# Reordered batch boundaries in two attention stages of an audio-tower kernel

## The chip, the cores and the metric

The kernel runs on one core of a Trainium2 chip. The metric is the device time of one execution in microseconds (us), as the median of several runs.

## What is computed

The input is 16 batches of 256 tokens with 192 features. Four residual blocks follow one another:

```python
h = tok(x)                      # keep the 179 tokens with the highest score, per batch
h = h + additive_attention(layernorm(h))   # 12 heads of 16, score = sum(tanh(q_t + k_s) * ws), softmax
h = h + quantised_ffn(layernorm(h))        # 768 hidden, gelu
h = h + integer_softmax_attention(layernorm(h))   # 12 heads of 16, p = exp2(floor z) * (1 + frac z)
h = h + expert_ffn(layernorm(h))           # 16 experts, each token goes to the best one
```

Two of them matter here. The first attention takes tanh of every pair (t, s) in every head, so ScalarE has 179 x 179 x 192 values a batch to go through. The second attention has plain dot products, a row maximum, a shift by it, a cast that makes powers of two, and a second product with the values.

## The kernel before

The five engines run programs written out by hand, with counting semaphores between them. Each engine takes its instructions in the order of its own text, so what stands in front of a waiting instruction on one engine is done and what stands behind it is not.

**First attention.** The work of a batch is 270 units (query columns), cut into 17 groups of up to 16 units (`GROUPS`), and the groups are taken two at a time as 9 duos (`DUOS`; the last duo has one group). For each group VectorE and GpSimd form the sums q + k (`dve_sums`, `pool_sums`, helper line 437) into one of four slots, ScalarE takes tanh in place (line 918), and TensorE multiplies by the score weights (`score_group`, line 1786). When a duo's two groups are scored, VectorE runs `smax`: a maximum (line 1273) and a subtraction into one of two `p_sb` buffers (line 1276). TensorE turns that buffer (`turn_duo`, line 1799), and ScalarE takes exp out of PSUM (`exps`, line 907). The loops go over b from 0 to 16 and g from 0 to 16. After each group come the extra steps of that place: `after_sums(b, g)` on VectorE, `after_scores(b, g)` on TensorE, and the exp on ScalarE. Some of these belong to the batch before, b - 1: its last duos (numbers 5 to 8 of 0 to 8), its context product, normalisation, output projection and residual sum. The buffers set three rings: a sum into a slot waits until the group four back is scored; a subtraction of duo p waits until duo p - 2 is turned (`need(dve, turned, p - 1)` in line 1275, where `turned` counts finished turns); a turn of duo p waits until the exp of duo p - 2 is done.

**Second attention.** One pass of the loop over b, on each engine, does the scores of batch b in three rounds, the context product of batch b - 1, the projections q, k, v of batch b + 1, and the gate and routing steps of the batches b - 4 and b - 5. TensorE runs `score_round` (line 1975), `gate_mm` and `prefix_mm` (gate logits and running counts), `context_first` and `context_last` (line 2021), `turn_peaks` (the row maxima turned, lines 2009 and 2011), `xq_turn`, `context_turn`, then `prob_round` three times (line 1975 again) with the `qk_mm` of the next batch between them. VectorE runs `max_round` (line 1481) for each score round, `gate_move`, `tail_peaks`, `shift_q` (line 1497), `ctx1_divide`, `norm4`, `choose` and `place` (lines 1572 to 1588, chains of very small operations), the `power_round`s, the residual sum, `v_move`, and `xq_make` for batch b + 2. The third score round writes into the PSUM banks of the first, so it waits for the first `max_round`. `xq_turn` turns the quantised input of the next batch into a part of the score banks (`x_turned`).

The boundary steps and the ring are these lines:

```python
need(dve, turned, p - 1)                       # smax, before the subtraction of duo p
if g in (1, 2): smax(b - 1, DUOS - 3 + g)      # VectorE, duos 7 and 8 of the batch before
if g in (1, 3): turn_duo(c, DUOS - 2 + g // 2) # TensorE, duos 7 and 8
if real(b) and g % 2 == 0 and g >= 4: turn_duo(b, (g - 4) // 2)   # duos 0 to 6
```

## Time and profile before

| | us |
|---|---|
| median of 3 runs | 1414.16 |
| lowest and highest | 1405.31 and 1418.28 |
| the profiled execution (it is the highest) | 1418.28 |
| span of its profile | 1416.4 |

The rest of the profiled execution, 1.9 us, lies outside the span. By stages of the span the first attention runs from 78 to 832 us, the quantised FFN to 934, its end and the scale of the second attention to 961, the second attention to about 1291 (its tail to 1320), and the experts to the end.

In the rows a time is in us unless marked ns. PE is TensorE's matmuls, PEld its weight loads, DVE is VectorE, ACT is ScalarE, POOL is GpSimd. A timeline row that ends in x2 or more merges several instructions. What stands in brackets is how long the engine was idle before it, and who ended that.

### The profile page before, as it was taken

Reading aid. Unit: us, or ns where it says so; the run is one execution under the profiler, and the core shown is the slowest. Engines: PE = TensorE matmul, PEld = TensorE weight load, DVE = VectorE, ACT = ScalarE, POOL = GpSimd, SP = SyncE. Lnnn points to the kernel's source line nnn. Section 1 sums busy time; section 2 is a strip of 40 time slices with the busy share of each in tenths; the row PEclk is TensorE's granted clock in tenths of the full one; section 3 lists DMA queues with packets and bytes.
Section 4 is the critical chain, followed back from the end, with each engine's and each line's share of the span. In section 5 each row is a group of like instructions: output and inputs, shape, how many; then the busy total and the mean of one; then the engine's idle time right before and its main releaser. Section 6 shows DMA issues by size and latency. Waiting matters only on the chain. (4 is left out here: it accounts for less than half of the span.)

```text
span 1416.4 us, 39002 instructions
## 1 busy us (share of the span) xinstructions
PE 1154.0 (81%) x16164; PEld 875.3 (62%) x16164; DVE 1106.0 (78%) x2109; ACT 1000.7 (71%) x921; POOL 862.3 (61%) x978
## 2 busy tenths in 40 slices
PE   4776888788878887887888779857999999998496
PEld 3454665566556655665556458844677777776496
DVE  8789999999999999999999958862556767675343
ACT  0479999999999999999999967732244334442142
POOL 4088888888888888889888976450012222123354
PEclk9899999999999999999999999975799999998598
DMA  9999998000000000000000011000000100001352
GB/s 251 360 359 359 355 341 294 4 2 3 2 2 2 2 2 2 2 3 2 2 2 2 2 33 37 0 1 1 1 2 10 54 17 18 18 17 32 98 157 62
DMA packets 75449, 103.06 MB, mean 73 GB/s; under 512 B 6303, under 2 KB 73640, under 8 KB 75282
## 3 DMA queue, kind: packets, MB, share of 16 engines
q1 hardware_dynamic: 63784, 87.90, 18.9%
q10 hardware_dynamic: 6860, 6.12, 1.7%
q0 software_dynamic: 4640, 6.65, 1.4%
q8 instruction: 127, 2.08, 0.6%
q14 instruction: 38, 0.31, 0.1%
HBM read 18.32 MB, written 83.85 MB: 72 GB/s over the span
## 5 line engine op out<-in xcount | busy, mean ns | idle before, releaser
L918 ACT ACTIVATE work<-work 128x2864 f32<-128x2864 f32 (+1 forms) x272 | 695.1, 2637 | 12.3 <-DVE work L437 11.4
L437 POOL TENSOR_TENSOR work<-shared 128x1253 f32<-128x1253 f32 (+1 forms) x272 | 613.7, 2266 | 130.5 <-PE psum L1786 94.2
L1786 PE MATMUL psum<-work,ws_place 128*32 128x179 f32 x8640 | 394.2, 321 | 150.2 <-ACT work L918 148.1
L437 DVE TENSOR_TENSOR work<-psum,shared 128x1611 f32<-128x1611 f32 (+3 forms) x288 | 487.9, 1722 | 0.6
L1786 PEld LDWEIGHTS psum<-work,ws_place 128*32 128x32 f32 x8640 | 257.0, 110 | 257.7 <-ACT work L918 205.5
L1975 PE MATMUL psum<-shared 32*64 32x179 f32 (+1 forms) x1728 | 140.3, 365 | 4.4 <-DVE peaks L1481 3.8
L1975 PEld LDWEIGHTS psum<-shared 32*64 32x64 f32 (+1 forms) x1728 | 80.6, 157 | 48.6 <-issue 35.4
L907 ACT ACTIVATE pt_region<-psum,bs_neg 128x512 f32<-128x512 f32 x144 | 104.3, 725 | 2.8 <-PE psum L1799 2.8
L805 POOL DMA_INDIRECT xs_dram<-w_store,slot_i x24 | 27.0, 1126 | 110.1 <-DVE slot_i L1588 90.7
L1276 DVE SCALAR_TENSOR_TENSOR p_sb<-psum,bs_col,s_top 128x358 f32<-128x358 f32 x144 | 82.2, 570 | 15.3 <-PE psum L1799 0.6
L1799 PE MATMUL psum<-ident,p_sb 128*128 128x128 f32 x544 | 91.6, 289 | 0.0
L757 POOL TENSOR_TENSOR tsum<-tstats 128x4 f32<-128x4 f32 (+1 forms) x16 | 3.6, 224 | 141.3 <-DVE tstats L1414 141.3
L995 ACT ACTIVATE pt_region<-psum 128x358 f32<-128x358 f32 x16 | 7.5, 468 | 114.1 <-PE psum L2021 114.1
L1273 DVE TENSOR_REDUCE s_top<-psum 128x2 f32<-128x358 f32 x144 | 71.6, 497 | 16.7 <-PE psum L1786 16.7
L1799 PEld LDWEIGHTS psum<-ident,p_sb 128*128 128x128 f32 x544 | 57.5, 142 | 41.1 <-issue 36.6
L988 ACT ACTIVATE pt_region<-psum 128x1074 int32<-128x1074 f32 x48 | 51.2, 1066 | 37.9 <-PE psum L1975 37.9
L1503 DVE TENSOR_SCALAR pt_region<-pt_region 128x1074 uint32<-128x1074 uint32 x48 | 37.6, 788 | 48.6 <-ACT pt_region L988 41.2
L1481 DVE TENSOR_REDUCE peaks<-psum 128x6 f32<-128x1074 f32 x48 | 60.0, 1275 | 14.4 <-PE psum L1975 13.8
L831 POOL DMA_INDIRECT out<-shared x38 | 37.4, 984 | 43.1 <-DVE shared L1684 24.0
L944 ACT ACTIVATE pt_region<-psum,b_col,w_scale 128x179 f32<-128x179 f32 x96 | 42.8, 496 | 19.2 <-PE psum L1740 19.2
L1677 DVE COPY shared<-psum 128x256 f32<-128x256 f32 x38 | 16.1, 424 | 50.5 <-PE psum L2159 50.4
L1945 PE MATMUL psum<-xqT,w1p 128*128 128x179 bf16 x480 | 49.8, 256 | 1.8 <-ACT shared L979 1.0
(365 smaller groups left out, 2002.2 us busy)
## 6 DMA issues: line engine op xcount, KB each, us to landing
xs_dram<-pad_row SPq DMA_DIRECT2D x23, 3088.0 KB, 27.6
pt_region<-xs_dram ACTq DMA_DIRECT2D x19, 193.0 KB
pt_region<-xs_dram SPq DMA_DIRECT2D x19, 193.0 KB, 2.4
xs_dram<-pad_row SPq DMA_DIRECT2D x1, 2895.0 KB, 27.1
work<-in_x SPq DMA_DIRECT2D x2, 768.0 KB, 10.2
work<-in_x ACTq DMA_DIRECT2D x2, 768.0 KB, 16.5
work<-in_L_ffn_W2T SPq DMA_DIRECT2D x1, 1536.0 KB
work<-in_L_ffn_W1T SPq DMA_DIRECT2D x1, 1536.0 KB
```

The source lines that it names most:

```text
L437: ins = eng.tensor_tensor(dst[:, a * KEEP:e * KEEP].rearrange("p (u s) -> p u s", s=KEEP), k[:, h * KP:h * KP + KEEP].unsqueeze(1).to_broa ...
L907: act.activation(pt[b % 2][:, :, 256 * k:256 * k + 128 * w], bank_pt[p % 2].rearrange("p (s c) -> p s c", s=2)[:, :, 0:128 * w], ACT.Exp, ...
L918: act.activation(a, a, ACT.Tanh).then_inc(tanh_done, 1)
L944: ins = act.activation(gelu[par][:, c * KEEP:(c + 1) * KEEP], ffn_banks[par][c // 2][:, c % 2 * KEEP:(c % 2 + 1) * KEEP], ACT.Gelu, bias=b ...
L988: act.activation(pt1[b % 2][:, r, :, :].rearrange("p (k s) t -> p k s t", s=2).bitcast(I32), score_slots[(r + 1) % 2], ACT.Copy).then_inc( ...
L1273: dve.tensor_reduce(top, s, AX.X, ALU.max).then_inc(top_step, 1)
L1276: dve.scalar_tensor_tensor(p_sb[p % 2][:, 0:w * KEEP].rearrange("p (a s) -> p a s", s=KEEP), s, bs_col[:, :], top.unsqueeze(2).to_broadcas ...
L1481: dve.tensor_reduce(peaks[:, r, :].rearrange("p (s k c) -> p k s c", s=2, k=4)[:, 0:3, :, HD], score_slots[r % 2], AX.X, ALU.max, negate=T ...
L1786: ins = pe.matmul(bank_s[p % 2][32 * quad:32 * quad + 32, at:at + KEEP], ws_place[:, j, :], arg_slot(n)[:, u * KEEP:(u + 1) * KEEP], start ...
L1799: ins = pe.transpose(bank[:, 256 * s + 128 * a:256 * s + 128 * a + 128], src[:, a * KEEP + 128 * s:a * KEEP + 128 * s + 128], ident[:, :])
L1945: ins = pe.matmul(out, lhs, rhs, start=(n == 0), stop=(n == len(terms) - 1))
L1975: return pe.matmul(out, one[32 * j:32 * j + 32, r, lo:hi], two[32 * j:32 * j + 32, r, 0:KEEP], start=True, stop=True)
```

## The change

In the first attention, on VectorE, the maxima of the batch before's duos 7 and 8 go from after groups 1 and 2 to after groups 0 and 1; the copies of its context from after groups 9 and 11 to after 8 and 10; the copy of the values (`pre_v`) from after group 0 to after group 16 of the batch before. On TensorE the turns of duos 0 to 5 go from after groups 4, 6, ... 14 to after groups 5, 7, ... 15, and those of duos 6, 7 and 8 from after group 16 and the next batch's 1 and 3 to after the next batch's 0, 1 and 2. On ScalarE one exp goes from after group 1 to after group 2.

In the second attention TensorE puts the gate products and the first context product between score rounds 0 and 1, the second context product between rounds 1 and 2, and `context_turn` ahead of `turn_peaks` and `xq_turn`. VectorE puts `choose` and `place` ahead of `max_round` 1 and `ctx1_divide` ahead of `shift_q`. `xq_turn` writes into the bank `bank_out` in place of the score banks, and so waits until `ctx1_divide` of the batch before has read that bank; that wait stood in `qk_mm` before.

```diff
@@ ScalarE, first attention
-                    if g in (0, 1, 3, 4) and real(b - 1):
-                        exps(b - 1, DUOS - 4 + (0, 1, 3, 4).index(g))
+                    if g in (0, 2, 3, 4) and real(b - 1):
+                        exps(b - 1, DUOS - 4 + (0, 2, 3, 4).index(g))
@@ ScalarE, xqT_out
-                act.activation(xqT[c % 2][:, :, 0:TP], x_turned[:, :, 0:TP], ACT.Copy)
-                act.activation(xqT[c % 2][:, :, TP:WIDE], x_turned[:, :, TA:TP], ACT.Copy).then_inc(xqT_ready, 1)
+                turned = bank_out.bitcast(BF16)[:, 0:512].rearrange("p (r t) -> p r t", r=2)
+                act.activation(xqT[c % 2][:, :, 0:TP], turned[:, :, 0:TP], ACT.Copy)
+                act.activation(xqT[c % 2][:, :, TP:WIDE], turned[:, :, TA:TP], ACT.Copy).then_inc(xqT_ready, 1)
@@ VectorE, after_sums
-                    if g in (1, 2):
-                        smax(b - 1, DUOS - 3 + g)
-                    if g in (9, 11):
-                        ctx_keep(b - 1, (g - 9) // 2)
+                    if g in (0, 1):
+                        smax(b - 1, DUOS - 2 + g)
+                    if g in (8, 10):
+                        ctx_keep(b - 1, (g - 8) // 2)
@@
-                if b and g == 0 and real(b):
-                    pre_v(b)
+                    if g == 16:
+                        pre_v(b + 1)
@@ VectorE, second attention
             for b in range(B):
-                max_round(b, 0)
-                max_round(b, 1)
+                if real(b):
+                    max_round(b, 0)
                 if real(b - 4) or real(b - 5):
                     gate_move(b - 4)
-                max_round(b, 2)
-                tail_peaks(b)
-                shift_q(b)
+                if real(b - 4):
+                    choose(b - 4)
+                if real(b - 5):
+                    place(b - 5)
+                if real(b):
+                    max_round(b, 1)
+                    max_round(b, 2)
+                    tail_peaks(b)
                 if real(b - 1):
                     ctx1_divide(b - 1)
+                if real(b):
+                    shift_q(b)
                 if real(b - 3):
                     norm4(b - 3)
                 if b == B - 1:
                     norm4(B - 3)
-                if real(b - 4):
-                    choose(b - 4)
-                if real(b - 5):
-                    place(b - 5)
@@ TensorE, after_scores
-                    if g in (1, 3):
-                        turn_duo(c, DUOS - 2 + g // 2)
+                    if g in (0, 1, 2):
+                        turn_duo(c, DUOS - 3 + g)
@@
-                if real(b) and g % 2 == 0 and g >= 4:
-                    turn_duo(b, (g - 4) // 2)
+                if real(b) and g % 2 and g >= 5:
+                    turn_duo(b, (g - 5) // 2)
@@ TensorE, xq_turn and qk_mm
                 pe.wait_ge(xq_ready, c + 1)
+                need(pe, ctx1_ready, c - 1)
+                b16 = bank_out.bitcast(BF16)
...
                     pe.wait_ge(xqT_ready, c + 1)
-                    need(pe, ctx1_ready, c - 1)
@@ TensorE, second attention
             for b in range(B):
-                score_round(b, 0)
-                score_round(b, 1)
+                if real(b):
+                    score_round(b, 0)
                 if real(b - 4):
                     gate_mm(b - 4)
                 if real(b - 5):
                     prefix_mm(b - 5)
-                score_round(b, 2)
                 if real(b - 1):
                     context_first(b - 1)
+                if real(b):
+                    score_round(b, 1)
+                if real(b - 1):
                     context_last(b - 1)
-                turn_peaks(b)
+                if real(b):
+                    score_round(b, 2)
+                if real(b - 1):
+                    context_turn(b - 1)
+                if real(b):
+                    turn_peaks(b)
                 if real(b + 1):
                     xq_turn(b + 1)
-                if real(b - 1):
-                    context_turn(b - 1)
```

## Rows read from the trace of the kernel before

**Rows 1.** Busy us of PE, PEld, DVE, ACT, POOL; clock: two attention stages
```profile
78.00:831.70 753.70, 604.39 (x10838) 438.76 (x10838) 698.32 (x851) 749.92 (x416) 654.54 (x351) 0.99 0.23 78
...
961.00:1291.00 330.00, 316.19 (x3699) 231.98 (x3699) 204.49 (x542) 125.49 (x242) 62.36 (x216) 0.87 0.06 17
```

**Rows 2.** The page's costliest groups: the tanh of ScalarE, first attention
```profile
L918 ACT ACTIVATE work<-work 128x2864 f32<-128x2864 f32 (+1 forms) x272 | 695.1, 2637 | 12.3 <-DVE work L437 11.4
```

**Rows 3.** Timeline of ScalarE at a batch boundary (start us, us, engine)
```profile
309.35 4.77 ACT L918 ACTIVATE work<-work 128x2506 f32<-128x2506 f32 x2
314.01 0.69 ACT L907 ACTIVATE pt_region<-psum,bs_neg 128x512 f32<-128x512 f32 x1
314.58 2.59 ACT L918 ACTIVATE work<-work 128x2864 f32<-128x2864 f32 x1
317.06 0.69 ACT L907 ACTIVATE pt_region<-psum,bs_neg 128x512 f32<-128x512 f32 x1
```

**Rows 4.** Timeline of TensorE there: scores L1786, transposes L1799, weight loads PEld
```profile
313.05 0.66 PE L1799 MATMUL psum<-ident,p_sb 128*128 128x128 f32 x4
...
317.23 1.43 PE L1786 MATMUL psum<-work,ws_place 128*32 128x179 f32 x32 [1.62 <-ACT work L918]
...
318.59 0.42 PEld L1799 LDWEIGHTS psum<-ident,p_sb 128*128 128x128 f32 x4 [0.28 <-issue]
```

**Rows 5.** Timeline of VectorE there: subtraction L1276, sums L437
```profile
315.98 0.40 DVE L1276 SCALAR_TENSOR_TENSOR p_sb<-psum,bs_col,s_top 128x179 f32<-128x179 f32 x1
316.30 3.57 DVE L437 TENSOR_TENSOR work<-psum,shared 128x1611 f32<-128x1611 f32 x2
```

**Rows 6.** Timeline of VectorE at the last batch's end: a subtraction behind transposes
```profile
829.21 0.40 DVE L1276 SCALAR_TENSOR_TENSOR p_sb<-psum,bs_col,s_top 128x179 f32<-128x179 f32 x1 [0.23 <-PE psum L1799]
```

**Rows 7.** Three passes of the second attention: length, TensorE busy, granted clock
```profile
1017.50:1037.70 20.20, 18.58 (x228) 0.92 0.01 2
...
1058.50:1077.10 18.60, 18.53 (x243) 1.00 0.01 2
...
1097.20:1117.50 20.30, 20.21 (x245) 0.92 0.32 95
```

**Rows 8.** Timeline of VectorE: the query shift of passes 4 and 14
```profile
1066.64 0.71 DVE L1497 TENSOR_TENSOR shared<-shared,psum 128x537 f32<-128x537 f32 x1 [1.34 <-PE psum L2011]
...
1263.37 0.71 DVE L1497 TENSOR_TENSOR shared<-shared,psum 128x537 f32<-128x537 f32 x1 [1.34 <-PE psum L2011]
```

**Rows 9.** Timeline of TensorE, second attention: a wait, then the pass of 1058.50
```profile
1021.75 1.35 PE L1975 MATMUL psum<-shared 32*128 32x179 f32 x18 [1.62 <-DVE peaks L1481]
...
1058.50 2.63 PE L1975 MATMUL psum<-shared 32*128 32x179 f32 x36
1061.06 0.40 PE L1739 MATMUL psum<-wg,xT_wide 128*128 128x16 f32 x2
...
1063.48 0.51 PE L2021 MATMUL psum<-pt_region,shared 128*32 128x179 f32 x8
...
1065.44 0.55 PE L2009 MATMUL psum<-ident,peaks 128*128 128x128 f32 x3
...
1067.42 1.35 PE L1975 MATMUL psum<-shared 32*128 32x179 f32 x18
...
1077.06 2.63 PE L1975 MATMUL psum<-shared 32*128 32x179 f32 x36
```

**Rows 10.** Timeline of VectorE in the pass that begins at 1097.21
```profile
1099.49 2.46 DVE L1481 TENSOR_REDUCE peaks<-psum 128x6 f32<-128x1074 f32 x2
1101.86 0.18 DVE L1555 COPY logits<-psum 128x32 f32<-128x32 f32 x1
...
1104.16 0.33 DVE L1490 COPY peaks_tail<-peaks 64x6 f32<-64x6 f32 x2
...
1109.55 0.19 DVE L1572 TENSOR_REDUCE top<-logits 128x2 f32<-128x32 f32 x1 [0.15 <-DVE pt_region L1542]
...
1111.44 0.17 DVE L1588 CAST slot_i<-slot_f 128x2 uint32<-128x2 f32 x1
```

More of the change, by code:

```diff
@@ L174, in build @@
         peakT = score_banks[1][:, :, 0:TP]
-        x_turned = score_banks[0][:, 0:2, 384:512].bitcast(BF16)
         xn3 = work[:, 0:2 * B * D].rearrange("p (k d) -> p k d", d=D)
@@ L1937, in xq_turn @@
                     for t in range(2):
-                        ins = pe.transpose(x_turned[:, r, t * TA:t * TA + TA],
+                        ins = pe.transpose(b16[:, r * WIDE + t * TA:r * WIDE + t * TA + TA],
                                            x[:, t, DA * r:DA * r + DA], ident16[:, :])
```

## The prediction

> **What bounds the kernel now.** I read the busy times by stage first, then the costliest groups, then the timeline of one batch boundary on three engines, and last the passes of the second attention. In the first attention ScalarE is busy 749.92 of 753.70 us [rows 1], and its tanh had 12.3 us of idle time before it over the whole stage, 11.4 of them a single wait [rows 2]. ScalarE is the bound there, and in the steady part it has no gap at all. An order that adds no ScalarE work can gain nothing in that stage; it can only open a gap. In the second attention TensorE is busy 316.19 of 330 us at a mean granted clock of 0.87 [rows 1]. The reader is to see that a pass takes 18.6 us where the clock stays at 1.00 and 20.2 or 20.3 where it reads 0.92 [rows 7]. From the query shift of pass 4 to that of pass 14 are ten passes in 196.73 us [rows 8], 19.67 us each on the mean.
>
> **Part A, first attention: a ring that closes one group later.** A subtraction of duo p waits until duo p - 2 is turned. At the boundary that is duo 8 behind duo 6. Before, duo 6 is turned at 313.05, right after the last group of its batch [rows 4], and the subtraction of duo 8 runs at 315.98 without waiting [rows 5]. After the change duo 6 is turned behind group 0 of the next batch on TensorE, and the subtraction of duo 8 stands after group 1 on VectorE, ahead of the sums of group 2. Both programs are in order. So the tanh of group 2 now hangs on the tanh of group 0 through this chain, in the times of before:
>
> - tanh of group 0 ends at 314.12 (309.35 + 4.77) [rows 3]; the scores of group 0 begin 0.05 later, at 314.17 (a tanh row and the score row behind it are apart by as much);
> - the transposes begin 1.36 after the scores (317.23 to 318.59) and take 0.66 [rows 4]: 315.53 to 316.19;
> - the subtraction of duo 8 starts about 0.05 later. That it really waits for transposes when they come late, the last batch shows, with 0.23 us of idle time [rows 6]. The sums begin 0.32 after it (315.98 to 316.30) and take 1.82, from half of the merged 3.57 and the overlap [rows 5]: 316.56 to 318.38;
> - the tanh of group 2 can begin at about 318.45.
>
> ScalarE is ready sooner. Its exp begins at 314.01, the tanh of group 1 at 314.58 and the next instruction at 317.06 [rows 3]. As the second exp moves behind group 2, that next instruction is the tanh of group 2. The gap is 318.45 - 317.06 = 1.4 us, in each of the 15 boundaries with a next batch: **+20.7 us**. The exp that is moved is no gain, since its 0.57 us are only done later. What is late next: scores of group 2, then everything by the same 1.4 us, which refills the slack of VectorE and GpSimd, so I add nothing further. The other moved steps (copies of context and values, turns of duos 0 to 5) I walked through one batch: TensorE's odd groups now hold a turn beside their other work, so some scores come later, and VectorE and GpSimd still write each group's sums before ScalarE gets to it, at the narrowest place (groups 0 and 1) only just. Those places cost nothing as long as that lead of the sums covers them; if it fails at one, by the length of one turn, 0.66 us a batch [rows 4].
>
> Bounds of A: a gap of 1.0 us if the transposes cost only what follows their weight loads of 0.42, 15 us in all; 1.4 + 0.66 = 2.06 us if the thinnest cover fails, 31 us. The transposes' loads start at 318.59, 0.28 us of issue after the scores' own [rows 4], so nothing ran ahead there and I take 1.4. The Trainium skill, TensorE: Matmul & The Clock Gate, section Step-by-step: what each phase is for, has it that the queue can pull weight loads ahead of running matmuls, while matmuls keep their order. By that rule the gap would be the 1.0 and the total 6 us lower; the trace does not show it for these.
>
> **Part B, second attention.** Passes 0 to 3 have no gate work. TensorE waits 1.62 us for the first maximum there [rows 9], and the granted clock of that pass reads 0.92 [rows 7]. The change puts context products into the wait. I walk one such pass: Part of the products then hides behind the maxima, but the third maximum loses the cover that it had; of the 1.62 us I count 0.5 as gained in each of three passes: **-1.5 us**.
>
> From pass 4 on the wait was already filled by gate products: in the pass of 1058.50 two score rounds take 2.56, gate and a rest of waiting 1.1, the third round 1.3, context products 1.96 (1063.48 to 1065.44) [rows 9]. These 1.96 us hid the third maximum. Now TensorE has done all of this by 6.9 us into the pass. VectorE's chain is longer than it was: first maximum begins 2.28 after the pass (1097.21 to 1099.49) and takes 1.23, gate copies 0.3, then the moved `choose` and `place`, 2.06 (1109.55 to 1111.61), then the second maximum 1.23 [rows 10]: 2.28 + 1.23 + 0.3 + 2.06 + 1.23 = 7.1 us. The third maximum and the tail copies take 1.23 + 0.5 more [rows 10], to 8.85. What follows is serial as before, from the turned peaks to the first probability round 1.98 (1065.44 to 1067.42), and from there to the next pass 9.64 (to 1077.06) [rows 9]. The pass is 8.9 + 1.98 + 9.64 = 20.5 us at full clock against 18.6. TensorE now has about 1.05 us without work before the peaks and 0.6 before the probability round (`context_turn` and `xq_turn` fill the rest). In the pass that had 1.62 us of such idle time the clock read 0.92, which is 8 in 100 of 20.2, or 1.6 us [rows 7]. The new idle time is as long, in every pass, so I take one such fall in each: 20.5 + 1.6 = 22.1. Against 19.67 that is 2.4 us in ten passes, **+24 us**; the passes before and after these I leave at their time. B is 24 - 1.5 = 22.5.
>
> Bounds of B: no fall at all, 20.5 - 19.67 = 0.8, +8 - 1.5 = 6.5; two falls a pass, 20.5 + 3.2 = 23.7, +40 - 1.5 = 38.5. The second is possible since the gate products, which come before such a fall in the pass of 1097.20 [rows 7], are still there. The Trainium skill, in What's actually happening of the same page, says that the default is the throttled state and activity releases it. By that rule less dense TensorE work does not get the clock back, so it speaks for one fall or two.
>
> The move of `xq_turn` to another bank costs nothing: it waits for `ctx1_divide`, which on VectorE follows the tail copies at once, and on TensorE `turn_peaks` runs meanwhile and takes about as long. Without that cover it would be a few tenths a pass. `norm4` and the routing steps come to GpSimd at a time when it only waits.
>
> **Sum.** 20.7 + 22.5 = 43.2. The profiled execution, 1416.4 of span and 1.9 around it, would go from 1418.28 to 1461.5. It was the highest of the three runs; from the median of 1414.16 the sum gives **1457.4 us**.
>
> **Rivals.**
> 1. The clock stays up although TensorE idles: A as above, B 6.5: 1414.16 + 27.2 = 1441.4. For it: a pass with gate work ran whole at 1.00 [rows 7]. Against it: the idle time is new.
> 2. Two falls a pass: 20.7 + 38.5 = 59.2, 1473.4.
> 3. The gap in A is hidden, because VectorE somehow keeps its lead; B alone: 1436.7. Against it: the chain does not depend on any lead.
> 4. Not slower: the second attention regains its clock. If `choose` and `place` don't hold up the second maximum and denser TensorE work keeps 1.00 everywhere, ten passes go from 19.67 to 18.6 (-10.7) and three early ones lose their 1.62 (-5): -16. With A it is 1419, no change. The point from which it decides is a pass of 18.6 or less against a chain on VectorE that gives 20.5. Only if A were absent too would it be 1398.
>
> **How the numbers follow.** Forecast 0.45, rival 1 0.22, rival 2 0.15, rival 3 0.06, rival 4 0.07, and with A absent too 0.05. The first four are slower by over 1% (above 1428.3; about 1% is what a measurement can tell from no change): 0.88. Same 0.07, faster 0.05. The range takes rival 1 with A at its lower bound of 15 (1435.7), and rival 2 with A at its upper bound (1483.7); the mixed cases below are left out: 1434 to 1484.
>
> **What the profile of the changed kernel would show.** A: an idle time of about 1.4 us before one tanh in 17, released by VectorE's sums, 15 times; in the groups, the tanh's idle time near 33 in place of 12.3. If that idle time is near 12, A is wrong. B: passes of 22 us, VectorE's second maximum behind `place`, TensorE idle before the turned peaks. Passes near 18.6 would make B wrong in sign; passes of 20.5 with the clock at 1.00 would make only the fall wrong.

## The result and the profile after

| | before | after |
|---|---|---|
| median | 1410.11 us (4 runs) | 1459.53 us (4 runs) |
| lowest and highest | 1405.31 and 1418.28 | 1448.93 and 1460.97 |
| ratio of the means | | 1.0328, 95% interval 1.0254 to 1.0404 |
| profiled execution, span | 1418.28, 1416.4 | 1448.74, 1446.8 |

The changed kernel is 49.4 us slower by the medians and 30.5 us by the two profiled executions. The profiled execution of before was the slowest of its runs and that of after the fastest, 8.2 above its median and 10.8 below its median, and these two make up the 19 us between 49.4 and 30.5. The ratio is one of means (1410.95 and 1457.24), so it is a little below the 1.0350 that the medians give. Line numbers after are shifted by at most 5: L917 is the tanh that was L918, L436 the sums, L1789 the scores of the first attention, L1802 its transposes, L1979 the scores of the second, L2025 its context products, L2013 and L2015 the turned peaks.

The 30.5 us of the profiles, place by place, from the residual sums and query shifts of VectorE's timeline (times from the start of the span): the first attention's last residual sum begins 20.0 us later (843.53 and 863.57); from there to the first query shift it is 3.4 us less (138.8 and 135.4); from the first to the last of the 16 query shifts 12.9 us more (308.2 and 321.1); behind it 0.8 more.

**First attention.** The page's costliest groups of the kernel after, tanh of ScalarE and subtraction of VectorE:

```profile
L917 ACT ACTIVATE work<-work 128x2864 f32<-128x2864 f32 (+1 forms) x272 | 688.8, 2578 | 32.2 <-DVE work L436 31.3
...
L1276 DVE SCALAR_TENSOR_TENSOR p_sb<-psum,bs_col,s_top 128x358 f32<-128x358 f32 x144 | 82.1, 570 | 43.9 <-PE psum L1802 30.7
```

The idle time before tanh went from 12.3 [rows 2] to 32.2 us, and the subtraction waits 30.7 us for transposes. The boundary that answers to [rows 3 to 5], on ScalarE, TensorE and VectorE:

```profile
318.55 0.71 ACT L906 ACTIVATE pt_region<-psum,bs_neg 128x512 f32<-128x512 f32 x1
319.12 2.62 ACT L917 ACTIVATE work<-work 128x2864 f32<-128x2864 f32 x1
322.96 2.59 ACT L917 ACTIVATE work<-work 128x2864 f32<-128x2864 f32 x1 [1.23 <-DVE work L436]
```
```profile
318.73 1.43 PE L1789 MATMUL psum<-work,ws_place 128*32 128x179 f32 x32 [1.04 <-ACT work L917]
320.09 0.66 PE L1802 MATMUL psum<-ident,p_sb 128*128 128x128 f32 x4
320.09 0.42 PEld L1802 LDWEIGHTS psum<-ident,p_sb 128*128 128x128 f32 x4 [0.28 <-issue]
321.79 1.43 PE L1789 MATMUL psum<-work,ws_place 128*32 128x179 f32 x32 [1.04 <-ACT work L917]
```
```profile
318.35 0.34 DVE L1273 TENSOR_REDUCE s_top<-psum 128x1 f32<-128x179 f32 x1
320.78 0.40 DVE L1276 SCALAR_TENSOR_TENSOR p_sb<-psum,bs_col,s_top 128x179 f32<-128x179 f32 x1 [2.10 <-PE psum L1802]
321.11 3.57 DVE L436 TENSOR_TENSOR work<-psum,shared 128x1611 f32<-128x1611 f32 x2
```

The reader is to see the chain in order of time: scores of group 0 at 318.73, transposes of duo 6 at 320.09, end of them and subtraction of duo 8 at 320.78 after 2.10 us of waiting, sums of group 2 at 321.11, tanh of group 2 at 322.96. There are 15 such gaps of 1.23 or 1.24 us. A batch takes 48.17 us in place of 46.83, which is 1.34 more: tanh instructions that follow one another start 2.48 apart and overlap a little, so a gap costs 0.11 more than its idle time says. In three batches there are also two short gaps of 0.25 and 0.27 us, ahead of the tanh of group 13 and of the next batch's group 0; those batches take 49.5, and the one behind each 47.7.

**Second attention.** Both attention stages as in [rows 1], then passes as in [rows 7] (busy us of PE, PEld, DVE, ACT, POOL; granted clock; DMA). A fall of the clock below is a stretch in which the granted clock reads 0.50, the lower of its two levels; a pass that has one reads a mean of 0.86 or 0.92:

```profile
78.00:855.00 777.00, 614.02 (x10879) 447.49 (x10880) 696.46 (x852) 752.98 (x418) 655.13 (x356) 0.98 0.22 76
979.00:1330.00 351.00, 318.89 (x3765) 233.25 (x3766) 211.18 (x563) 129.67 (x248) 63.70 (x220) 0.91 0.06 17
```
```profile
1117.50:1138.00 20.50, 18.99 (x247) 14.13 (x249) 13.87 (x41) 8.22 (x17) 2.13 (x3) 1.00 0.30 92
...
1240.70:1261.20 20.50, 18.99 (x247) 14.12 (x247) 13.88 (x41) 8.25 (x16) 2.07 (x3) 1.00 0.05 16
1261.20:1285.70 24.50, 22.99 (x313) 17.18 (x313) 17.69 (x52) 8.91 (x18) 7.47 (x30) 1.00 0.04 13
```

From the shift of pass 4 to that of pass 13 nine passes take 20.54 or 20.55 us each, all at a granted clock of 1.00, with TensorE idle for 1.5 us. The passes around them differ: the one from the shift of pass 3 takes 20.43 us (18.56 before), that from the shift of pass 13 takes 24.49. The pass that begins at 1117.32, on TensorE and VectorE (it answers to [rows 9, 10]):

```profile
1117.32 1.35 PE L1979 MATMUL psum<-shared 32*128 32x179 f32 x18
...
1121.07 1.35 PE L1979 MATMUL psum<-shared 32*128 32x179 f32 x18
1122.35 0.51 PE L2025 MATMUL psum<-pt_region,shared 128*32 128x179 f32 x8
...
1123.10 1.35 PE L1979 MATMUL psum<-shared 32*128 32x179 f32 x18
...
1126.26 0.55 PE L2013 MATMUL psum<-ident,peaks 128*128 128x128 f32 x3 [1.00 <-DVE peaks_tail L1490]
...
1128.22 1.35 PE L1979 MATMUL psum<-shared 32*128 32x179 f32 x18 [0.51 <-DVE shared L1497]
...
1137.86 1.35 PE L1979 MATMUL psum<-shared 32*128 32x179 f32 x18
```
```profile
1119.59 1.28 DVE L1481 TENSOR_REDUCE peaks<-psum 128x6 f32<-128x1074 f32 x1
...
1121.12 0.19 DVE L1572 TENSOR_REDUCE top<-logits 128x2 f32<-128x32 f32 x1
...
1123.08 2.69 DVE L1481 TENSOR_REDUCE peaks<-psum 128x6 f32<-128x1074 f32 x2
...
1125.88 0.32 DVE L1490 COPY peaks_tail<-peaks 64x6 f32<-64x6 f32 x2
```

VectorE works through from 1119.59 to 1126.20 without a gap: first maximum, gate copies, `choose` and `place`, the second and third maxima back to back, tail copies. TensorE waits 1.00 us for them and then 0.51 us for the shift.

### The profile page after: what moved, and what is told of

It is laid out like the page before. It is cut to its first block and busy times, and to the rows that moved or that the text cites. A ratio compares the mean times of both kernels' runs of the same rounds, so it can differ in the third digit from the quotient of the medians.

```text
span 1446.8 us, 39002 instructions
## 1 busy us (share of the span) xinstructions
PE 1153.0 (80%) x16164; PEld 874.5 (60%) x16164; DVE 1105.7 (76%) x2109; ACT 1003.6 (69%) x921; POOL 861.9 (60%) x978
## 5 line engine op out<-in xcount | busy, mean ns | idle before, releaser
L917 ACT ACTIVATE work<-work 128x2864 f32<-128x2864 f32 (+1 forms) x272 | 688.8, 2578 | 32.2 <-DVE work L436 31.3
L436 POOL TENSOR_TENSOR work<-shared 128x1253 f32<-128x1253 f32 (+1 forms) x272 | 613.5, 2267 | 151.6 <-PE psum L1789 117.8
L1789 PE MATMUL psum<-work,ws_place 128*32 128x179 f32 x8640 | 397.6, 325 | 165.8 <-ACT work L917 165.6
L436 DVE TENSOR_TENSOR work<-psum,shared 128x1611 f32<-128x1611 f32 (+3 forms) x288 | 486.5, 1722 | 0.6
L1789 PEld LDWEIGHTS psum<-work,ws_place 128*32 128x32 f32 x8640 | 261.7, 112 | 274.4 <-ACT work L917 214.2
L1979 PE MATMUL psum<-shared 32*64 32x179 f32 (+1 forms) x1728 | 142.5, 367 | 8.1 <-DVE shared L1497 8.1
L1276 DVE SCALAR_TENSOR_TENSOR p_sb<-psum,bs_col,s_top 128x358 f32<-128x358 f32 x144 | 82.1, 570 | 43.9 <-PE psum L1802 30.7
L1979 PEld LDWEIGHTS psum<-shared 32*64 32x64 f32 (+1 forms) x1728 | 81.1, 159 | 56.5 <-issue 36.5
L1503 DVE TENSOR_SCALAR pt_region<-pt_region 128x1074 uint32<-128x1074 uint32 x48 | 34.6, 721 | 98.4 <-ACT pt_region L988 98.4
L906 ACT ACTIVATE pt_region<-psum,bs_neg 128x512 f32<-128x512 f32 x144 | 95.3, 663 | 1.6 <-PE psum L1802 1.5
L1802 PE MATMUL psum<-ident,p_sb 128*128 128x128 f32 x544 | 89.5, 285 | 0.4 <-ACT pt_region L906 0.4
L969 ACT ACTIVATE xqT<-psum 128x384 bf16<-128x384 bf16 x16 | 7.8, 490 | 101.6 <-PE psum L1943 101.6
L1802 PEld LDWEIGHTS psum<-ident,p_sb 128*128 128x128 f32 x544 | 60.1, 142 | 27.7 <-issue 23.0
L943 ACT ACTIVATE pt_region<-psum,b_col,w_scale 128x179 f32<-128x179 f32 x96 | 42.8, 496 | 18.6 <-PE psum L1743 18.6
```

Source lines behind the costliest of these rows:

```text
L436: ins = eng.tensor_tensor(dst[:, a * KEEP:e * KEEP].rearrange("p (u s) -> p u s", s=KEEP), k[:, h * KP:h * KP + KEEP].unsqueeze(1).to_broa ...
L906: act.activation(pt[b % 2][:, :, 256 * k:256 * k + 128 * w], bank_pt[p % 2].rearrange("p (s c) -> p s c", s=2)[:, :, 0:128 * w], ACT.Exp, ...
L917: act.activation(a, a, ACT.Tanh).then_inc(tanh_done, 1)
L943: ins = act.activation(gelu[par][:, c * KEEP:(c + 1) * KEEP], ffn_banks[par][c // 2][:, c % 2 * KEEP:(c % 2 + 1) * KEEP], ACT.Gelu, bias=b ...
L1276: dve.scalar_tensor_tensor(p_sb[p % 2][:, 0:w * KEEP].rearrange("p (a s) -> p a s", s=KEEP), s, bs_col[:, :], top.unsqueeze(2).to_broadcas ...
L1789: ins = pe.matmul(bank_s[p % 2][32 * quad:32 * quad + 32, at:at + KEEP], ws_place[:, j, :], arg_slot(n)[:, u * KEEP:(u + 1) * KEEP], start ...
```

## The experiments

Each run stands beside runs of the kernel before on the same chip. The ratio is that of the means, so it can differ from what the two medians give. "Shift to shift" is a pass length read off the query shift L1497.

| run | median us | before there | ratio, 95% interval |
|---|---|---|---|
| first_only | 1440.65 | 1411.23 | 1.0232, 1.0176 to 1.0288 |
| second_only | 1435.03 | 1411.23 | 1.0182, 1.0120 to 1.0245 |
| turn6_back | 1424.85 | 1411.23 | 1.0105, 1.0037 to 1.0173 |
| after_again | 1460.36 | 1411.23 | 1.0374, 1.0302 to 1.0446 |
| sub8_back | 1421.34 | 1413.31 | 1.0059, 1.0037 to 1.0081 |
| route_back | 1432.29 | 1413.31 | 1.0107, 1.0059 to 1.0155 |
| route_early | 1431.60 | 1413.31 | 1.0120, 1.0095 to 1.0145 |
| xq_late | 1407.57 | 1413.31 | 0.9958, 0.9940 to 0.9977 |
| copies_only | 1414.75 | 1413.28 | 1.0000, 0.9980 to 1.0021 |
| turns_only | 1415.64 | 1413.28 | 1.0011, 0.9994 to 1.0029 |
| gate_mid | 1409.32 | 1413.28 | 0.9966, 0.9947 to 0.9986 |
| ctx_split | 1410.71 | 1407.09 | 1.0028, 0.9998 to 1.0059 |

### The two halves of the change

`first_only` is the kernel before with the edits of the first attention alone, `second_only` with those of the second alone, `after_again` is the changed kernel unaltered.

```diff
# first_only: the edits in after_sums, after_scores and ScalarE's exps
# second_only: the edits in xqT_out, xq_turn, qk_mm and the two loops over b
```

> Only the edits of the first attention, on the kernel before. Theory (ring: the subtraction of duo 8 waits for the turn of duo 6 behind group 0): a gap of 1.23 us before the tanh of group 2 in 15 batches, stage 20 us longer, total 20 us over before, some 1430. Rival (the second attention or a change of clock elsewhere made most of it): under 10 us over before.

> Only the edits of the second attention, on the kernel before. Theory (VectorE's chain gives the pass): passes of 20.5 us at a granted clock of 1.00 where the clock stays up, and over before by 13 us in such an execution, by up to 29 us where the clock falls in each pass. If the two parts of the change add up, this and first_only together are the 49 us between the medians. Rival (the parts hide each other): the two sum to well over or under 49.

> The changed kernel once more, unedited. Its executions so far took 1449 us at a mean clock of 0.943 or 1459 to 1461 at 0.936 to 0.938. Theory (the clock falls in passes of the second attention in the slower ones): if the profile is of a slow one, passes of about 22 us with a clock of 0.92, and the first attention as long as in the other profile. Rival (something else differs): passes of 20.5 us also there, and the 10 us in another stage.

The halves cost 29.4 and 23.8 us by their medians, together 53 where the whole change costs 49: they add up, and neither hides the other. The costliest group of `first_only`:

```profile
L918 ACT ACTIVATE work<-work 128x2864 f32<-128x2864 f32 (+1 forms) x272 | 688.8, 2579 | 31.7 <-DVE work L437 30.9 <-POOL work L437 0.8
```

Its first attention has the same 15 gaps and the same batch of 48.18 us, and its passes of the second attention from pass 4 on take as long as those of before (18.56 to 20.51 us). `second_only` has tanh idle for 11.9 us, so no gap was added there, and passes of 20.54 at a clock of 1.00.

`after_again` shows a second profiled execution of the changed kernel, 1460.01 us, 11.3 longer than the first. Its first attention is the same (from the first to the last residual sum 696.8 us in one, 696.7 in the other). The difference is in the second attention, 332.7 against 321.1 us. Two passes of it, one like the others and one with a clock fall:

```profile
1103.20:1123.70 20.50, 18.99 (x247) 14.15 (x248) 13.90 (x41) 8.23 (x17) 7.68 (x30) 1.00 0.05 16
1123.70:1147.40 23.70, 22.19 (x247) 16.36 (x250) 13.94 (x41) 8.52 (x17) 2.15 (x3) 0.86 0.26 80
```

The same 247 matmuls keep TensorE busy 3.2 us longer in the second. Two of the nine passes from pass 4 to 13 are longer in that way, and one early pass takes 25.18 us. I had expected passes of about 22 us with a clock of 0.92, a fall in each, and that was wrong: seven of the nine have none. TensorE's timeline has the place of the fall, the probability rounds and projections behind the two waits of a pass:

```profile
1134.49 1.75 PE L1979 MATMUL psum<-shared 32*128 32x179 f32 x18 [0.51 <-DVE shared L1497]
1136.18 1.68 PE L1950 MATMUL psum<-xqT,w1p 128*128 128x179 bf16 x10
1137.79 2.38 PE L1979 MATMUL psum<-shared 32*128 32x179 f32 x18
...
1142.38 1.35 PE L1979 MATMUL psum<-shared 32*128 32x179 f32 x18
```

The round of 2.38 us takes 1.35 at full clock. The half clock lasts from about 1135 to 1142, twice as long as a fall in the dense passes of before, and costs 3.1 us.

### First attention: what the gap hangs on

`turn6_back` is `first_only` with the turn of duo 6 at its old place, `sub8_back` is `first_only` with the maximum and subtraction of duo 8 at theirs. Each opens the ring of duo 6 and duo 8 at the other end.

```diff
# turn6_back, TensorE
-                    if g in (0, 1, 2):
-                        turn_duo(c, DUOS - 3 + g)
+                    if g in (1, 2):
+                        turn_duo(c, DUOS - 3 + g)
-                if real(b) and g % 2 and g >= 5:
-                    turn_duo(b, (g - 5) // 2)
+                if real(b) and (g % 2 and g >= 5 or g == 16):
+                    turn_duo(b, (g - 5 + (g == 16)) // 2)
# sub8_back, VectorE
-                    if g in (0, 1):
+                    if g in (0, 2):
                         smax(b - 1, DUOS - 2 + (g > 0))
```

> The first attention's edits as in first_only, but the turn of duo 6 goes back to after group 16 of its own batch. Theory (ring of duo 6 and duo 8): the gap before the tanh of group 2 is gone, the stage is as long as before, total 1410. Rival (turns behind odd groups make scores late, and sums later): the gap stays or moves to another group, total 1425 to 1430.

> The kernel before with the first-attention edits, except that the maximum and subtraction of duo 8 stand after group 2 again (the turn of duo 6 stays behind group 0 of the next batch). Theory, the ring holds up only what stands behind the subtraction: the gap of 1.23 us before the tanh of group 2 is gone in all 15 batches (18 us), but the other moved turns then show as in the run with the turn of duo 6 put back, 0.95 us a batch at two small gaps: about 1425 us. Rival, the late turns cost only together with duo 6 turned at the end of a batch: 1413 us. Second rival, the subtraction waits in the new place just as long: 1440 us.

In both all fifteen gaps of 1.23 us are gone. So the ring is what made them, and it takes both ends: the late turn and the early subtraction. Neither kernel comes back to the time of before; for `turn6_back` I had expected that, 1410 us, and it missed by 15. A batch takes 47.78 us in both, 0.95 more than before, with two short gaps in nearly every batch. In `sub8_back`, ScalarE and then VectorE ahead of the first of the two gaps:

```profile
347.00 2.59 ACT L918 ACTIVATE work<-work 128x2864 f32<-128x2864 f32 x1 [0.25 <-DVE work L437]
...
358.16 2.59 ACT L918 ACTIVATE work<-work 128x2864 f32<-128x2864 f32 x1 [0.27 <-DVE work L437]
```
```profile
331.89 0.53 DVE L1285 COPY work<-psum 128x360 f32<-128x360 f32 x1 [2.96 <-PE psum L1813]
332.34 0.52 DVE L1273 TENSOR_REDUCE s_top<-psum 128x2 f32<-128x358 f32 x1
...
345.14 3.57 DVE L437 TENSOR_TENSOR work<-psum,shared 128x1611 f32<-128x1611 f32 x2
```

The moved context copy (L1285) waits 2.96 us for TensorE's context product with the later groups' sums queued behind it, and from there VectorE has no idle time until it writes the sums of group 13 late, at 345.14. The second gap comes behind the moved copy of the values, 0.60 us of VectorE directly ahead of the sums of group 0. The next two runs ask which of the moved steps does it.

```diff
# copies_only: the kernel before with this alone
-                    if g in (9, 11):
-                        ctx_keep(b - 1, (g - 9) // 2)
+                    if g in (8, 10):
+                        ctx_keep(b - 1, (g - 8) // 2)
-                if b and g == 0 and real(b):
-                    pre_v(b)
+                    if g == 16:
+                        pre_v(b + 1)
# turns_only: the kernel before with this alone
-                if real(b) and g % 2 == 0 and g >= 4:
-                    turn_duo(b, (g - 4) // 2)
+                if real(b) and (g % 2 and g >= 5 or g == 16):
+                    turn_duo(b, (g - 5 + (g == 16)) // 2)
```

> The kernel before with nothing changed but two copies of VectorE in the first attention: the context copies after groups 8 and 10 in place of 9 and 11, and the copy of the values after group 16 in place of after the next batch's group 0. Theory, it is these copies that use up VectorE's lead where duo 8's subtraction is out of the way: the context copy waits for TensorE's context product ahead of the sums, and the copy of the values (0.60 us) stands ahead of the sums of group 0. Then tanh waits shortly once or twice a batch, 0.4 to 0.9 us a batch, idle time before tanh 16 to 18 us in place of 12.3, and about 1420 us. Rival, the lead of the sums covers the copies and the turns are what uses it up: no gaps, batches of 46.83, about 1412 us.

> The kernel before with nothing changed but TensorE's turns of duos 0 to 5, which stand after the odd groups 5, 7, ... 15 in place of 4, 6, ... 14 (duo 6 after group 16, duos 7 and 8 as before). Theory, VectorE's copies use up the lead and the turns alone are covered: no gaps but the one of the start, batches of 46.8 to 47.0, about 1412 us. Rival, the late turns delay the context product or exp: batches of 47.3 to 47.8, about 1420 us.

My expectation for `copies_only` missed: it has no gap at all behind the stage's start, and its time is that of before. `turns_only` has three gaps of 0.25 us in the whole stage and again the time of before, although its subtractions now wait 21.4 us for transposes in the stage, where the kernel before has 0.6. The row of the stretch from 200 to 800 us:

```profile
L1276 DVE SCALAR_TENSOR_TENSOR p_sb<-psum,bs_col,s_top 128x358 f32<-128x358 f32 (+1 forms) x115 | 65.6, 570 | 27.1 <-PE psum L1799 16.7
```

So neither group of moves costs 0.95 us a batch when it stands alone. The traces suggest that together they do. The moved context copy waits for TensorE's context product 26.4 us in the 16 batches of `copies_only` and 42.4 in `sub8_back`, which fits late turns that make that product late. It is not shown, as no run has just these two groups: `turn6_back` and `sub8_back` also have the earlier maximum of duo 7, the later exp and the turns of duos 7 and 8 at their new places, and any of these can have a part in the 0.95. In the changed kernel that cost is mostly invisible, since the ring's gap of 1.23 us gives the sums new lead once a batch; it shows in three batches. That last reading rests on the comparison of these runs, not on a run that changes the gap's length alone.

### Second attention: which order makes the pass long

`route_back` is `second_only` with `choose` and `place` behind `norm4` again (TensorE's order new, VectorE's routing old; `ctx1_divide` stays ahead of the shift). `route_early` is the kernel before with only VectorE's order new.

```diff
# route_early, VectorE
                 max_round(b, 0)
-                max_round(b, 1)
                 if real(b - 4) or real(b - 5):
                     gate_move(b - 4)
+                if real(b - 4):
+                    choose(b - 4)
+                if real(b - 5):
+                    place(b - 5)
+                max_round(b, 1)
```

> The kernel before with the second-attention edits, except that choose and place stand behind norm4 again, as before (TensorE order new, VectorE's routing old). Theory, either order alone makes the pass long: TensorE has gate products and half of the context products ahead of score round 1, so that round ends 5.1 us into the pass and round 2 at 7.1 (times of the changed kernel's pass at 1117.32); third maximum 7.1 to 8.4, tail copies to 8.7, then 1.98 + 9.64 as before: passes of 20.3 to 20.4 us at full clock, and about 1433 us. Rival, the moved choose and place alone make it long: passes of 18.6 at full clock, about 1411 or below.

> The kernel before with nothing changed but VectorE's gate_move, choose and place, which stand ahead of max_round 1 (TensorE order old). Theory, either order alone is enough: the second maximum starts at 5.8 us into the pass, the third ends at 8.4, tail copies at 8.85, and TensorE waits 1.9 us with its context products done by 7: passes of 20.5 us at full clock, about 1433 us. Rival, the order of TensorE is what costs: the third maximum still lies behind the context products, passes of 18.6 us, about 1411.

Either order alone makes the pass long. Of the ten passes of `route_back` from the shift of pass 4 to that of pass 14, eight take 20.54 to 20.60 us and two 23.67 or 23.68. One of each kind:

```profile
1096.90:1117.50 20.60, 19.09 (x247) 14.13 (x250) 13.96 (x41) 8.30 (x17) 2.59 (x3) 1.00 0.32 92
...
1158.70:1182.30 23.60, 22.09 (x247) 16.26 (x247) 13.93 (x41) 8.42 (x16) 7.29 (x30) 0.86 0.05 13
```

The nine passes of `route_early` from pass 4 to 13 take 20.71 to 22.24 us, where I had expected 20.5 at full clock, with TensorE waiting up to 2.09 us for the tail copies:

```profile
1113.73 0.55 PE L2009 MATMUL psum<-ident,peaks 128*128 128x128 f32 x3 [2.09 <-DVE peaks_tail L1490]
```

The rival, that one of them alone is to blame, falls in both forms. The clock differs too: with TensorE's new order two of those ten passes have a fall (3.1 us longer each), with its old order and VectorE's new one most read 0.92. That is one execution of each, and the length of the waits differs as well (1.5 us a pass in the one, up to 2.1 ahead of the peaks in the other), so this doesn't tell order from waiting.

### Does a shorter wait or another place win the clock back?

`xq_late` is the kernel before with `xq_make` moved on VectorE, so that the first maximum of the early passes doesn't stand behind it. `gate_mid` adds to it the gate and prefix products between score rounds 0 and 1. `ctx_split` adds to that the first context product, also ahead of score round 1.

```diff
# xq_late, VectorE
                 max_round(b, 0)
+                if b and real(b + 1):
+                    xq_make(b + 1)
                 max_round(b, 1)
...
-                if real(b + 2):
-                    xq_make(b + 2)
# gate_mid, TensorE (gate_move goes ahead of max_round 1 on VectorE)
                 score_round(b, 0)
-                score_round(b, 1)
                 if real(b - 4):
                     gate_mm(b - 4)
                 if real(b - 5):
                     prefix_mm(b - 5)
+                score_round(b, 1)
# ctx_split, TensorE
                     prefix_mm(b - 5)
+                if real(b - 1):
+                    context_first(b - 1)
                 score_round(b, 1)
                 score_round(b, 2)
                 if real(b - 1):
-                    context_first(b - 1)
                     context_last(b - 1)
```

> The kernel before with xq_make moved on VectorE from the end of a pass to behind max_round 0 of the next. In the early passes that keeps the first maximum waiting until 2.8 us into the pass and TensorE idle for 1.62 us. Theory, what sets the pass is when the maxima are done: the first maximum starts at 1.35 in place of 2.8, the wait of 1.62 is gone in three or four passes, which take 18.6 us in place of 20.2; the later passes keep 18.6 or 20.3, as the third maximum then ends at 6.6 and the tail copies at 7.0, just as TensorE gets there. 5 to 7 us less than the kernel before, 1405 us. Rival, the quantised input comes too late for TensorE's turn of it or pushes the second maximum: passes of 19.5 and more in all of the stage, 1420 or more.

> The kernel before with xq_make behind max_round 0 of the next pass (as in the run of that name, 0.9958 of the time before) and also the gate and prefix products between score rounds 0 and 1 on TensorE, and gate_move ahead of max_round 1 on VectorE. In the kernel before and with xq_make late, the third score round behind the narrow prefix products and the context products behind it run at half clock for 3.1 us in most passes. Theory, place matters: with a full score round of wide products ahead and two behind, as in the changed kernel, where most passes stay at 1.00, the fall goes away, passes are 18.6 to 18.8 us, about 1397 us. Rival, the fall follows the narrow products wherever they stand: 20.3 us in most passes as before, the same time as with xq_make late, about 1407 us. Second rival, the changed kernel's clock is kept by its slower pass, 20.54, and a denser pass falls once whatever the order: again 1407 us, with the fall in another place of the pass.

> The kernel of the run gate_mid (xq_make late, gate and prefix products between score rounds 0 and 1) with one half more of the changed kernel's order on TensorE: the first context product stands behind the prefix products, ahead of score rounds 1 and 2; the second stays behind them. Score round 1 then ends 5.1 us into the pass and round 2 at 6.4; the third maximum 6.4 to 7.7, tail copies to 8.1, and 1.98 + 9.64 as before: passes of 19.7 us at full clock. Theory, it is the kind of work behind the narrow prefix products that decides on the clock (score rounds there: a fall in most passes; context products there: none in the changed kernel): most passes at 1.00 and 19.7 us against 20.3 with the fall, 4 us less than gate_mid, about 1404 us. Rival, it is the length of the changed kernel's pass or the rest of TensorE in it: falls of 3.1 us of half clock come back in most passes, 21.0 us and more, about 1418 us.

`xq_late` is a little faster than both kernels: 0.9958 of the time before, an interval that leaves out 1. Passes 1 and 2 take 18.03 us in place of 20.2: the wait of 1.62 us is gone, and so is the fall that each of them had. The later passes did not all keep 18.6. In most of them the clock falls 0.8 us behind the narrow gate and prefix products, in the third score round and the context products behind it. The rows of such a pass, and the granted clock in its fall:

```profile
1136.96 1.75 PE L1975 MATMUL psum<-shared 32*128 32x179 f32 x18
1138.64 0.83 PE L2021 MATMUL psum<-pt_region,shared 128*32 128x179 f32 x8
```
```profile
1137.80:1141.20 3.40, 3.40 (x48) 0.50 0.02 5
```

Those take 1.35 and 0.49 or 0.51 at 1.00. In `gate_mid` the gate and prefix products end at 1132.99, ahead of two score rounds, and the fall did not go with them:

```profile
1132.92 3.10 PE L1975 MATMUL psum<-shared 32*128 32x179 f32 x36
1135.95 0.83 PE L2021 MATMUL psum<-pt_region,shared 128*32 128x179 f32 x8
```
```profile
1134.90:1138.30 3.40, 3.40 (x44) 0.51 0.03 5
```

It begins at 1134.9, about 2 us behind the narrow products and in the middle of the wide ones. Counted from the query shift (1122.5 in the one, 1119.8 in the other) the falls begin after 15.3 and 15.2 us, at the same place of the pass. Shift to shift, passes 1 to 13 of `gate_mid` are those of `xq_late` within 0.02 us each (18.03, 18.03, 21.60, 18.74, 20.15, 20.37, 20.51, 20.37, 18.74, 18.90, 20.53, 20.39, 20.51), so the place of the gate products is worth nothing, and my expectation of 1397 missed by 12 us. The first rival, that the fall follows the narrow products wherever they stand, falls by these rows. Of the second, that a dense pass has its fall whatever the order, the time came out (1407 expected, 1409.3 measured), but the fall stayed in its place.

`ctx_split` is mixed: 1.0028 of the time before on its chip, and 1410.7 us where I had expected 1404. Six of its ten passes from 4 to 14 run at full clock as expected (19.80 to 20.12 us). In the other four (20.60 to 21.02 us) two falls are spread, which came at the turned peaks, after a wait of 1.06 us that every pass has. A pass at full clock, and the place of the first fall:

```profile
1066.10:1085.90 19.80, 18.74 (x246) 14.08 (x244) 13.93 (x40) 8.28 (x16) 8.41 (x30) 1.00 0.04 13
```
```profile
1154.74 0.84 PE L2009 MATMUL psum<-ident,peaks 128*128 128x128 f32 x3 [1.06 <-DVE peaks_tail L1490]
1155.37 1.38 PE L2011 MATMUL psum<-pair_eye,peaks_tail 128*128 128x64 f32 x6
```

From pass 4 to 14 it takes 202.9 us, against 199.2 in `gate_mid` and 209.4 in the changed kernel. The context products behind the narrow products do keep the clock there (0.51 and 0.48 us each). That fits the first theory, but this order brings a longer pass and a wait too, so it doesn't single out the kind of work. The order saves nothing, and no run here gives passes of 18.6 throughout. What decides on a fall stays open.

## Why the prediction came out as it did

The predicted 1457.4 us stand against 1459.5, inside the range. That is closer than the steps are, and the closeness is luck. The predicted increase was 43.2 us; the medians give 49.4, and the sum started from a median of before (1414.16) that a fourth execution took down to 1410.11. The two profiled executions give 30.5, nearer to the 27.2 of rival 1. And two steps erred in opposite directions.

- **What bounds the kernel.** It held. ScalarE in the first attention had no spare time, and every gap that was opened there is in the time.
- **Part A, the gap (+20.7).** The mechanism and its size held. The prediction had 1.4 us from the start at which ScalarE was ready to the start of the tanh of group 2, 15 times; measured are 1.34 a batch, 15 times, and 20.0 us at the stage's end. Each link of the chain is in the rows above: 1.36 from scores to transposes (predicted 1.36), 0.69 to the subtraction (0.71), 0.33 to the sums (0.32), 1.85 to the tanh (1.89). `turn6_back` and `sub8_back` show that it is this ring.
- **Part A, weight loads ahead.** The Trainium skill, TensorE: Matmul & The Clock Gate, section Step-by-step: what each phase is for, says that the queue can pull weight loads ahead of running matmuls; by that rule the prediction had a gap of 1.0 as its bound, and it took 1.4. The trace shows no load ahead here: the loads of the transposes start with them at 320.09, 1.36 us behind the scores, as in [rows 4], and the gap costs 1.34.
- **Part A, the other moved steps (0, or 0.66 a batch if the lead fails).** The lead failed in three batches, at groups 13 and 0 and not at 0 and 1, for 0.8 to 0.95 us each time. What the prediction did not see is that it fails in nearly every batch as soon as the large gap is gone, by 0.95 us. Neither the moved copies nor the late turns do that alone.
- **Part B, length of the pass (20.5 at full clock).** It held: 20.54, with the predicted 1.05 us of waiting before the peaks (1.00) and 0.6 before the probability round (0.51). The step named VectorE's chain with `choose` and `place` as the reason. `route_back` shows that TensorE's new order gives the same 20.5 without them. The walk had that in it, as 6.9 us for TensorE's work, a maximum of 1.23 and the tail copies of 0.5 make 8.6 in place of 8.85, but it didn't say so.
- **Part B, one clock fall in each pass (+1.6).** This step failed. In the profiled execution nine passes in a row have none, although TensorE idles for 1.5 us in each. In the second execution two of the nine have one, and it costs 3.1 us and not 1.6. So the term of 16 us for ten passes measured 0 in one and 6.2 in the other. The prediction took idle time as the measure, from an early pass whose wait was 1.62 us in one piece [rows 7, 9]. The trace of before already spoke against it: that fall begins at 1023.1, 15.5 us behind the shift, and in the passes of before with gate work and hardly any wait, that of 1097.20 [rows 7] among them, it begins 14.5 to 15.8 us behind the shift, at the same place. Its own list said that passes of 20.5 at 1.00 would make only the fall wrong, and that is how it came out. It leaned on the Trainium skill, section What's actually happening of the same page, that the throttled state is the default and activity releases it, as speaking for one fall or two in a less dense pass. The trace disagrees as far as that use of it goes: nine passes in a row with TensorE busy 18.99 of 20.50 us read 1.00, where a pass busy 20.21 of 20.30 reads 0.92 [rows 7]. Where a fall does come in the changed kernel, it comes behind the waits, as the second execution shows.
- **Part B, a stall that the prediction did not see.** The last of the ten intervals, from the shift of pass 13 to that of pass 14, went from 18.86 to 24.49 us, and the one behind it from 27.16 to 24.34, as a stall of VectorE came one pass earlier (last section). So the ten intervals of [rows 8] took 209.4 in one execution and 215.6 in the other, against a predicted 221.
- **Part B, the passes around the ten (-1.5 in three early ones, the rest left at their time).** This failed. The first three intervals were 25.28, 20.24 and 20.21 and became 26.10, 18.89 and 22.00, and 27.25, 25.18 and 18.88 in the second execution: +1.3 and +5.6. An early pass without a fall took 18.89 in place of 20.24, 1.35 us less. The fall that the old pass had is worth 1.6, so the wait itself gave none of the predicted 0.5; and a fall in one of the new passes took more than the gain back. The interval from pass 3 to pass 4 grew by 1.87 us, and the prediction had it unchanged.
- **Sum.** For the second attention the prediction had +22.5. By the profiles it is 12.9 and 24.5, by the medians of `second_only` 23.8. For the first attention +20.7 stand against 20.0 in the profile and 29.4 by the medians of `first_only`, whose interval (25 to 40 us) leaves out 20. Where those 5 us and more are has stayed open. The mean granted clock was 0.928 to 0.938 in the six executions of `first_only` and 0.936 to 0.956 in the eleven of before there, so more falls are a candidate, though part of that difference lies in the first attention (0.98 against 0.99 in the profiles). The clock in the second attention varied by 12 us between executions and kernels with the old order there (305.0 to 316.8 us from first to last shift), which one profile of each can't settle.
- **The rivals.** Rival 1 (clock stays up, B 6.5) was right for the nine passes and near the two profiled executions, and wrong for the medians, since the passes around the nine and some falls took what it left out. Rival 2 fell: two of the 18 passes of both executions cost as much as two falls, and 16 had none. Rivals 3 and 4 fell with the 15 gaps and with passes of 20.54.

## What to carry to other kernels

A ring of buffers between two in-order engines has two ends: before a step is moved on one engine, ask which step of the other waits for it and what stands behind that one. Here a turn one group later and a subtraction one group earlier gave 1.34 us a batch, and each alone none of that gap. Moves that are each free need not be free together, so test them together, and with the larger gaps out of the way, since those can hide a smaller cost. And idle time alone is a poor guide to the clock: look at how many passes of each kind show a fall before one is put in every pass.

## What the runs showed of the hardware

**A tiny copy of VectorE took 3 us beside a memset of GpSimd.** In the late pass that went from 18.86 to 24.49 us, VectorE, GpSimd and TensorE of the kernel after:

```profile
1290.21 3.36 DVE L1490 COPY peaks_tail<-peaks 64x6 f32<-64x6 f32 x2
```
```profile
1290.69 2.67 POOL L815 MEMSET work<- 128x3072 f32 x1
```
```profile
1293.63 0.90 PE L2013 MATMUL psum<-ident,peaks 128*128 128x128 f32 x3 [4.04 <-DVE peaks_tail L1490]
```

The copies take 0.32 us in other passes and 3.36 here, over the time of the memset; TensorE idles 4.04 us and then works at half clock until 1304 (clock 0.50 in 1293.6 to 1304.2). In the kernel before a power round, 0.72 us elsewhere, takes 3.69 us beside the same memset, and so it does in the profiles of eight other kernels with the old place of `choose` and `place` (`first_only`, `turn6_back`, `sub8_back`, `copies_only`, `turns_only`, `xq_late`, `gate_mid`, `ctx_split`). With `choose` and `place` moved it is the tail copies (`second_only`, `route_early`, both profiles of the changed kernel). In `route_back` VectorE is idle when the memset begins, at 1284.89 for 2.67 us. The power round that starts within it ends 0.58 us behind it and takes 1.75 in place of 0.72:

```profile
1286.39 1.75 DVE L1503 TENSOR_SCALAR pt_region<-pt_region 128x1074 uint32<-128x1074 uint32 x1 [2.45 <-ACT pt_region L988]
```

So the move did not create this stall, it put it in front of the turned peaks one pass earlier. No run moved the memset. The Trainium skill, SBUF — State Buffer, section SBUF: two separate sides, has VectorE, in some of its instructions, share a pair of ports with GpSimd, and the instruction that starts first holds the pair to its end. The ends fit that rule: the copies end at 1293.57, 0.2 us after the memset, and the power round of `route_back` ends after it too. The recorded starts don't: the copies begin 0.5 us ahead of the memset, while GpSimd still issues an indirect DMA. That issue alone is not it, as the copies at 1125.88 ran beside one in 0.32 us. No run here tests the rule.

**A fall of the clock has two prices.** It costs about 1.6 us in the dense passes of before (20.2 in place of 18.6 [rows 7]) and 3.1 us in passes of 20.5, where it lasts from 1135 to 1142. It came behind a wait in the changed kernel, and about 2 us behind narrow products, among wide ones, in `gate_mid`. How many falls there are differs between executions of one program: the second attention took 321.1 and 332.7 us in two executions of the changed kernel, while its first attention repeated within 0.1 us.
